# A causal attention layer between two feed-forward halves: the mean taken out of y instead of out of the weights, and pair 0's projections begun in the last feed-forward chunk

### What does this kernel compute?

```python
def _layernorm(x, eps=1e-5):
    m, v = mean(x), var(x)
    return (x - m) / sqrt(v + eps)

def attn(x):                                     # 16 heads of 64, causal
    q, k, v = x @ Q_w + Q_b, x @ K_w + K_b, x @ V_w + V_b
    scores = softmax(where(causal, -1e5, q @ k.T / 8))
    return (scores @ v) @ O_w + O_b

def ffn(x):                                      # 1024 -> 256 -> 4096 -> 256 -> 1024
    return gelu((x @ U1) @ V1 + b1) @ U2 @ V2 + b2

# x: [8, 2048, 1024] float32, one batch element for each core
x = x + 0.5 * ffn(layernorm(x))
x = x + attn(layernorm(x))
x = x + 0.5 * ffn(layernorm(x))
```

### What does the change do?

The mean of a chunk is kept as float32 (`mean2`, copied from PSUM by ScalarE); VectorE makes `xc = x - mean` for two feature tiles at a time and then `y = xc * rstd`, also for two. For the last chunk GpSimd makes two of the four pieces of `xc`, VectorE scales all four, and a projection waits for each quarter of y instead of all of it. The centering of the weights is gone, so a weight is ready when GpSimd has cast it. Pair 0's weights are loaded and cast during chunks 1 and 2 (through buffers of their own, `wst0`), and V for key tiles 0 to 3 and most of 4 and 5 and q and k of chunks 0 and 1 are put between the steps of the last chunk, two units a step (a unit is one q or k matmul or two V matmuls). Behind the steps the order is new: q and k of chunk 2, V tiles and the norm's statistics stand between one another, ScalarE squares x itself, the Ln table is loaded by a `warm` activation ahead of the chain, and q and k of chunk 2 and q of chunk 3 are evacuated by ScalarE. The rates at which the windows pull their units are lowered by the centering's share.

```diff
@@ -143,6 +145,10 @@
     pb = at("pb", [2, 2, TC], BF16, R_QK + 4 * KB)
     qm = at("qm", [2, 2, TC], BF16, R_QK + 8 * KB)
     sq1 = at("sq1", [NM, TC], BF16, R_W + 8 * KB)
+    mean2 = at("mean2", [TC], F32, R_V + 12 * KB)
+    xc = at("xc", [2, 2, TC], F32, R_V + 14 * KB)
+    xcl = at("xcl", [2, 2, TC], F32, R_W + 8 * KB)
+    wst0 = at("wst0", [3, NM, 128], F32, R_V)
 
...
 
-    def qk_units(p, which, ch, q="dve"):
-        b = main_bank()
+    def qk_units(p, which, ch, q="dve", b=None):
+        b = main_bank() if b is None else b
         for k in range(NM):
             do("qk", p, which, ch, k, b, q)
             yield
 
-    def v_units(gr, kt0):
-        b = main_bank()
+    def v_units(gr, kt0, b=None):
+        b = main_bank() if b is None else b
         for u in range(8):
             do("v", gr, kt0, u, b)
             yield
...
         do("bound_out", p, side_bank())
         yield
 
-    def center_units(pieces):
-        do("center", tuple(pieces), side_bank())
-        yield
-        yield
-
-    def qk_pieces(p):
-        return [("q", p), ("k", p)]
-
-    def v_pieces(gr):
-        return [("v", gr, 0), ("v", gr, 1)]
-
-    def mid(p, main, which):
-        for u, _ in enumerate(main, 1):
-            yield
-            if u == 4:
-                for w, ch in which:
-                    yield from norm_units(p, w, ch)
-
-    def go(units):
-        for _ in units:
+    def go(units, n=None):
+        for _ in islice(units, n):
             pass
 
...
@@ -281,7 +269,7 @@
     put(0, 31, "cast_v2")
     for c in range(1, NCH):
         for m in range(8):
-            put(c, 3 + (3 * m) // 2, "tile", 1, c - 1, m, (7, 5, 6)[m % 3])
+            put(c, 3 + (3 * m) // 2, "tile", 1, c - 1, m, (7, 5, 6)[m % 3] if c < NCH - 1 else (7, 5)[m % 2])
             if m % 2:
                 put(c, 3 + (3 * m) // 2, "prep", 2, c - 1, m // 2)
         put(c, 17, "stat", 2, c - 1, 7, 5)
@@ -290,55 +278,93 @@
                 put(c, 14 + i, "prep", 1, c + 1, i)
             put(c, 20, "stat", 1, c + 1, 6, 7)
         put(c, 23, "break1", c, 5, 6)
-        for m in range(8):
-            put(c, 26 + (3 * m) // 4, "scale", c - 1, m)
+        for i in range(2):
+            put(c, 21 + i, "center", c - 1, i)
+        for i in range(4):
+            put(c, 26 + (3 * i) // 2, "scale", c - 1, i)
+            if i < 2:
+                put(c, 26 + (3 * i) // 2, "center", c - 1, i + 2)
     put(1, 9, "keep")
-    put(1, 20, "v_ones", 0)
-    put(2, 18, "v_ones", 1)
+    put(1, 20, "load_vb", 0)
+    put(1, 20, "load_cf")
+    for w in range(2):
+        put(1, 20, "load_qk", 0, w)
+        put(2, 1 + w, "cast_qk", 0, w)
+    for j in range(2):
+        put(1, 20, "load_v", 0, j)
+        put(2, 6 + 3 * j, "cast_v", 0, j)
+    put(2, 14, "v_ones", 0)
     put(2, 20, "q_zeros", 1)
-    put(3, 1, "load_qk", 0, 0)
-    put(3, 1, "load_qk", 0, 1)
-    put(3, 1, "load_vb", 0)
-    put(3, 1, "load_cf")
-    for w in range(2):
-        put(3, 6 + w, "cast_qk", 0, w)
-    put(3, 14, "go", lambda: center_units(qk_pieces(0)))
-    for j in range(2):
-        put(3, 14, "load_v", 0, j)
-        put(3, 20, "cast_v", 0, j)
-    put(3, 22, "go", lambda: center_units(v_pieces(0)))
-    for kt in (0, 2):
-        put(3, 23, "go", lambda kt=kt: v_units(0, kt))
-    for w in range(2):
-        put(3, 24, "load_qk", 1, w)
+
+    def fill(s, n, units, each=2):
+
+        for k in range(n):
+            put(3, s + k, "go", units, each)
+
+    fill(1, 4, v_units(0, 0, 6))
+    fill(6, 4, v_units(0, 2, 6))
+    fill(11, 4, qk_units(0, 0, 0, b=6))
+    fill(16, 4, qk_units(0, 1, 0, b=6))
+    put(3, 20, "norm", 0, 0, 0, 5)
+    fill(21, 4, qk_units(0, 0, 1, b=7))
+    put(3, 24, "norm", 0, 1, 0, 5)
+    fill(25, 4, qk_units(0, 1, 1, b=6))
+    put(3, 29, "norm", 0, 0, 1, 5)
+    v4 = v_units(0, 4, 7)
+    fill(32, 1, v4, 4)
+    fill(33, 1, v4, 3)
     ffn_steps(1)
-    do("q_zeros", 0)
-
-
-
-    go(qk_units(0, 0, 0))
+
+
+
+    k2, v6, v8 = qk_units(0, 1, 2, "act", 6), v_units(0, 6, 5), v_units(0, 8, 7)
+    do("warm")
+    go(v4)
+    go(k2, 4)
     for m in range(NM):
-        do("tile", 1, 3, m, (5, 3, 4, 0, 1, 2)[m % 6])
+        do("tile", 1, 3, m, (3, 4, 0)[m % 3])
         if m % 2:
             do("prep", 2, 3, m // 2)
-    for kt in (4, 6, 8):
-        go(v_units(0, kt))
-    do("stat", 2, 3, 5, 3)
+        if m == 1:
+            go(k2)
+    do("norm", 0, 1, 1, 7)
+    go(v6, 2)
+    for i in range(4):
+        do("last_sum", i, 1, 2)
+        if i < 3:
+            go(v6, 2)
+    do("stat_mean_sq", 2, 3)
+    do("stat_var", 2, 3)
+    for i in range(4):
+        do("center", 3, i)
     do("root2")
-    go(qk_units(0, 1, 0, "act"))
-    go(mid(0, qk_units(0, 0, 1), [(0, 0)]))
-    for m in range(NM):
-        do("scale", 3, m)
-    go(mid(0, qk_units(0, 1, 1, "act"), [(1, 0)]))
-    go(mid(0, qk_units(0, 0, 2), [(0, 1)]))
-    go(mid(0, qk_units(0, 1, 2, "act"), [(1, 1)]))
-    go(mid(0, v_units(0, 10), [(0, 2)]))
-    go(mid(0, qk_units(0, 0, 3), [(1, 2)]))
-    go(qk_units(0, 1, 3, "act"))
-    go(mid(0, v_units(0, 12), [(0, 3)]))
-    go(mid(0, v_units(0, 14), [(1, 3)]))
+    for i in range(4):
+        do("scale", 3, i)
+    go(v6)
+    go(v8)
+    go(qk_units(0, 0, 2, "act", 6))
+    v10 = v_units(0, 10, 3)
+    q3, k3 = qk_units(0, 0, 3, "act", 4), qk_units(0, 1, 3, "dve", 0)
+    for i in range(4):
+        go(v10, 2)
+        go(q3, 2)
+        go(k3, 2)
+        if i == 0:
+            do("norm", 0, 1, 2, 1)
+        elif i == 2:
+            do("norm", 0, 0, 2, 2)
+    do("q_zeros", 0)
+    do("v_ones", 1)
+    for w in range(2):
+        do("load_qk", 1, w)
+    go(v_units(0, 12, 6))
+    do("norm", 0, 1, 3, 5)
+    v14 = v_units(0, 14, 7)
+    go(v14, 4)
+    do("norm", 0, 0, 3, 1)
     do("bound", 0)
-    go(bound_units(0))
+    go(v14)
+    do("bound_out", 0, 6)
 
 
 
@@ -370,10 +396,7 @@
         if gr < 4:
             side[9] = last_norm()
             side[10] = bound_units(p + 1)
-            if more:
-                side[11] = center_units(qk_pieces(p + 2))
         if new:
-            side[3] = center_units(v_pieces(gr))
             after[1] = [("cast_v", gr, j) for j in range(2)]
         if more:
             after[4] = [("load_qk", p + 2, 0)]
@@ -384,7 +407,6 @@
             for w in range(2):
                 do("cast_qk", 1, w)
             yield
-            yield from center_units(qk_pieces(1))
         if new:
             do("load_vb", gr)
             for j in range(2):
@@ -402,8 +424,6 @@
             yield
             yield
             yield from bound_units(p + 1)
-            if more:
-                yield from center_units(qk_pieces(p + 2))
 
     def window7():
         for m in range(NM):
@@ -462,9 +482,9 @@
                 do(*hooks[p, k])
             do("s", i)
             if p == 0:
-                want = (1 if k == 0 else 0 if k < 4 else (k - 3) * 115 / 36)
+                want = (1 if k == 0 else 0 if k < 4 else (k - 3) * 109 / 36)
             elif p < NP - 2:
-                want = (k + 1) * (96 + 9 + 2 + (2 if p % 2 == 0 else 0)) / 39.5
+                want = (k + 1) * (96 + 9) / 39.5
             elif p == NP - 2:
                 want = (k + 1) * 78 / 39.5
             else:
...
@@ -567,7 +585,13 @@
         return root.at((3, c))
 
     def qk_made(p, which, ch):
-        return (k_act if which == 1 and p == 0 else qk_dve).at((p, which, ch))
+        return (qk_act if BY_ACT[p, which, ch] else qk_dve).at((p, which, ch))
+
+    def centered(c, i):
+
+        if c == NCH - 1 and i >= 2:
+            return x_centered_pool.at((c, i)), xcl[:, i - 2]
+        return x_centered.at((c, i)), xc[:, i % 2]
 
     def pt_made(i):
         return (masked if steps[i][3] >= steps[i][4] - 2 else exped).at(i)
@@ -586,6 +610,14 @@
     STG_CAST = {"u1": u1_ready, "v1": v1_cast, "u2": u2_cast, "v2": v2_cast}
     PIECE = {("q", p): (0, wqk[:, 0]) for p in range(NP)} | {("k", p): (1, wqk[:, 1]) for p in range(NP)} | {
         ("v", gr, j): (j, wvb[:, :, 128 * j:128 * (j + 1)]) for gr in range(4) for j in range(2)}
+    EARLY = {("q", 0): 0, ("k", 0): 1, ("v", 0, 0): 2, ("v", 0, 1): 0}
+
+    def staged_weight(key):
+
+        if key in EARLY:
+            return wst0[:, EARLY[key]], ld_wst0[EARLY[key]]
+        return wst[:, PIECE[key][0]], ld_wst[PIECE[key][0]]
+
     FFN = {1: (u1b, v1b, u2b, v2b, hb, pb, qm), 3: (u1c, v1c, u2c, v2c, hb2, pb2, qm2)}
 
 
...
+            elif name == "last_sum":
+                i, b1, b2 = a
+                key = 2, NCH - 1
+                if i == 0:
+                    bank(b1)
+                    bank(b2)
+                w.wait_ge(*xb_made(*key, i))
+                for k in (2 * i, 2 * i + 1):
+                    mm = e.matmul(ps[:, b1, :], ones, yb[:, NCH - 1, k, :], start=(k == 0), stop=(k == NM - 1))
+                if i == 3:
+                    mm.then_inc(*mean_mm.mark(key))
+                w.wait_ge(*sq_made(*key, i))
```

(193 more changed lines are left out.)

1 line of the change is left out of this document (removed).

### What did one profiled run look like?

How to read it: one execution, slowest core, us unless ns; L and a number is a source line. 1 busy time by engine, 2 the same in 40 slices (tenths; PEclk the granted TensorE clock), 3 DMA queues, 4 the chain that set the end, 5 groups by cost and what they waited for, 6 DMA issues and landing times.

```text
span 919.2 us, 14059 instructions; the slowest of 8 cores (914.6 to 919.2 us)
## 1 busy us (share of the span) xinstructions
PE 834.1 (91%) x4245; PEld 407.7 (44%) x4328; DVE 432.4 (47%) x643; ACT 630.5 (69%) x792; POOL 196.7 (21%) x207
## 2 busy tenths in 40 slices
PE   4899999887779999999999999989698989999997
PEld 1334444443435546455464554644243434444442
DVE  2247474465456464755547555454434340133222
ACT  2765757542358788888888888899854616766764
POOL 0114051332121222312123121221214130030200
PEclk9999999998899999999999999999899999999999
DMA  8895005210011100201003010010550000021022
GB/s 262 251 330 217 1 2 63 65 28 0 12 46 47 46 1 1 69 36 47 1 2 84 21 47 1 1 71 0 159 162 1 1 24 1 3 90 68 26 92 92
DMA packets 17208, 56.79 MB, mean 62 GB/s; under 512 B 2032, under 2 KB 3312, under 8 KB 16624
## 3 DMA queue, kind: packets, MB, share of 16 engines
q1 hardware_dynamic: 17136, 55.88, 20.1%
HBM read 42.24 MB, written 13.63 MB: 61 GB/s over the span
## 4 chain that ended last, share of the span: by engine, by line
PE 73%; DVE 8%; issue 7%; ACT 6%; DMA 3%; SPq 1%; DVEq 0%; POOL 0%; ACTq 0%; another core or an unknown queue 0%; POOLq 0%
PE ps L802 12%; PE ps L819 11%; PE ps L686 10%; PE ps L751 8%; PE ps L782 6%; PE ps L830 5%; PE ps L670 5%; PE ps L671 4%; PE ps L608 4%; DVE QZ L1119 3%; PE ps L619 2%; DMA stg<-v 2%; ACT pt L943 2%; ACT LR L963 1%; PE ps L760 1%
## 5 line engine op out<-in xcount | busy, mean ns | idle before, releaser
L943 ACT ACTIVATE pt<-ps,small 128x1024 bf16<-128x1024 f32 x320 | 322.7, 1026 | 88.6 <-PE ps L802 80.5
L877 ACT ACTIVATE hb<-ps,cols 128x512 bf16<-128x512 f32 x256 | 173.2, 687 | 82.6 <-PE ps L671 79.8
L819 PE MATMUL ps<-pt,V 128*128 128x512 bf16 (+3 forms) x631 | 171.3, 353 | 8.6 <-DVE attn L1177 7.1
L802 PE MATMUL ps<-QZ,KM 128*128 128x512 bf16 (+3 forms) x620 | 168.7, 352 | 10.7 <-ACT pt L943 6.3
L1275 POOL TENSOR_TENSOR pt<-pt,cb 128x256 bf16<-128x256 bf16 x128 | 86.4, 681 | 387.1 <-ACT pt L943 386.3
L751 PE MATMUL ps<-yb,wqk 128*128 128x512 bf16 x496 | 145.4, 387 | 4.7 <-DVE small L1141 3.7
L819 PEld LDWEIGHTS ps<-pt,V 128*128 128x128 bf16 x640 | 60.3, 99 | 74.5 <-issue 18.3
L802 PEld LDWEIGHTS ps<-QZ,KM 128*128 128x128 bf16 x640 | 61.0, 99 | 67.8 <-issue 21.4
L686 PE MATMUL ps<-hb,u2b 128*128 128x512 bf16 x249 | 74.0, 379 | 2.6 <-ACT hb L877 2.2
L686 PE MATMUL ps<-hb,u2c 128*128 128x512 bf16 x250 | 74.2, 379 | 2.3 <-ACT hb L877 1.6
L782 PE MATMUL ps<-wvb,yb 128*128 128x256 bf16 x512 | 70.9, 272 | 4.0 <-issue 3.5
(11 more groups left out here) (108 smaller groups left out, 875.4 us busy)
## 6 DMA issues: line engine op xcount, KB each, us to landing
x<-x SPq DMA_DIRECT2D x16, 512.0 KB, 12.8
out<-x SPq DMA_DIRECT2D x32, 256.0 KB, 2.1
stg<-u SPq DMA_DIRECT2D x10, 512.0 KB, 12.0
stg<-v SPq DMA_DIRECT2D x10, 512.0 KB, 11.7
wst<-wq SPq DMA_DIRECT2D x8, 512.0 KB, 3.5
wst<-wk SPq DMA_DIRECT2D x8, 512.0 KB, 5.4
wst<-wv SPq DMA_DIRECT2D x8, 512.0 KB, 6.3
wos<-wo SPq DMA_DIRECT2D x8, 512.0 KB, 4.3
```

Of the source, the lines that this page charges most:

```text
L802: mm = e.matmul(ps[:, 2 * sl + j, lo:TC], KM[s][:, 128 * kt:128 * (kt + 1)], QZ[s][:, h, TC * c + lo:TC * (c + 1)], start=True, stop=True)
L819: mm = e.matmul(ps[:, b, lo:TC], V[gr % 2][:, kt, pr, 64 * h:64 * h + 128], pt[:, i % 4, j, lo:TC], start=(kt == 0), stop=(kt == 4 * c + 3 ...
L877: e.activation(FFN[n][4][:, g % 4, :], ps[:, g % 3, :], AF.Gelu_apprx_tanh, bias=cols[:, C_B1 + fc:C_B1 + fc + 1]).then_inc(*gelu.mark((n, ...
L943: e.activation(pt[:, i % 4, :, lo:TC], ps[:, 2 * (i % 2):2 * (i % 2) + 2, lo:TC], AF.Exp, bias=nbias[:, 2 * (p % 2) + h:2 * (p % 2) + h + ...
```

### How fast was the old version?

| | us |
|---|---|
| time, median of 3 runs | 921.26 |
| lowest, highest | 920.04, 923.81 |
| the profiled execution's own time | 920.77 |
| its span on the slowest core (core 2) | 919.2 |
| spans of the eight cores | 914.6 to 919.2 |

### What was expected?

The prediction took TensorE to bound the kernel on both sides of the change, in the last chunk's steps and the attention windows. Its sum was 921.3 - 7 - 9 - 2 = 903 us, range 893 to 914.

### Faster or slower?

Change in run time: +0.84%.

The changed kernel takes 929.92 us (median of 4 runs, 928.12 to 930.25) against 921.52 us for the kernel before in the same comparison: a ratio of 1.0084, 95% interval 1.006 to 1.0107, so about 8 us slower. Its profiled execution has spans of 922.0 to 928.6 us on the eight cores, against 914.6 to 919.2 before.

What follows compares the result with a forecast made beforehand.

Steps and rivals of the forecast that it cites:

- TensorE is the limit in the windows, so removing 8.8 us of its work gives 7 us.: Attention windows: ten groups of centering matmuls removed, about 8.8 us of TensorE, counted as a gain of 7 us.
- the middle: Stretch from 192 to 246 us, between the last chunk's steps and the attention windows: a net gain of about 9 us.
- the clock and the table load 2 more: Same stretch: the early table load and a granted clock back near 1.0 give perhaps 2 us more.
- The last chunk's steps: Projections moved here, about 8.5 us of TensorE, fill 3.9 us of idle time; the stage grows by some 4 to 5 us.
- The stretch behind the steps: After the last chunk's steps: about 27 us of matmuls and some 9 us of waits, 36 to 37 instead of 50.
- The subtraction of the mean costs VectorE 1.2 us a piece, and in the last chunk V units stand on TensorE meanwhile.: Added on VectorE: 16 pieces at about 1.2 us, nearly all where it is half busy; only the last chunk's near the path.
- The strongest way to end slower: VectorE's last-chunk load delays banks, FFN steps and projections; middle loses its gain, windows give nothing: about 928 us; slower 0.04.

### Why was the prediction wrong?

I forecast 903 us and a gain of 2%; the kernel took 929.9 us, 0.8% more than before.

**The main cause** is one matmul that comes a step later in each of five windows. With the centering gone, the change also lowered the rate at which the windows pull projection matmuls between attention steps, from 107 or 109 to 105 units for 39.5 steps. By rounding, the last matmul of q of chunk 1 falls one step later. Its evacuation on VectorE (the copy of q out of PSUM) then stands behind an attention multiply that waits for ScalarE, starts 2 us later, and the matmul that sums q's squares for the norm, which has kept its place in TensorE's order, makes TensorE wait 2.4 to 3.5 us instead of 0.4. In most of these windows the granted clock falls to 1.2 GHz during or just behind the wait. What that adds is read from two windows of the slowest core with the same plan and the same wait of 2.44 us: 61.5 us with the fall and 59.4 without it, so about 2 us, and about as much is lost to the wait itself. Together windows 1 to 5 lose 3 to 6 us each, 22.1 us in all. It is shown from both sides: with only that matmul put back in its step the changed kernel took 906.1 us (one execution) and its five windows 286.4 us instead of 307.0; with the rate at 105.5 it took 902 to 903.5 us; and the kernel before, with nothing changed but the rate of 105, took 947.0 us instead of about 921. Two rivals are smaller. With GpSimd's weight casts moved away from the squares the five windows still took 305.4 us, and with the multiply moved behind the evacuation, the matmul left late, the kernel still took 926.5 us.

**"TensorE is the limit in the windows, so removing 8.8 us of its work gives 7 us."** This step failed. The work did go, but instead of gaining, windows 1 to 5 took 22.1 us more. I priced matmuls and put the change of order at nothing without a reason: I had the diff's line with the new rate in front of me and took no account of it. In the trace of before TensorE was already held at two of these norm matmuls in each window, 0.7 us at that of chunk 0 and 0.4 us at that of chunk 1. That says that the chain from evacuation over squares to norm matmul had no slack there, and the runs agree: the evacuation of chunk 1 started 2.06 us later and the wait grew by 2.04 us. The size of the term itself was not too high. Seven of the ten groups of centering matmuls lie in windows 1 to 5, at 0.89 us about 6.2 us; with the old rates put back these windows took 280.2 us against 284.9 before, a gain of 4.7 us, and at 105.5 of 3.2 us. The other three groups are in window 0, which fell by 7.7 us: there the centering of pair 1's weights on VectorE had also kept the scores waiting for 2.8 us, and the clock had been low. With the old rates the whole kernel took 903.3 us (one execution), the very number that I forecast. Its parts were others, 12.4 us from windows 0 to 5 and 8.1 from the middle where I had said 7 and 11, with some 2 us lost again behind them, so that it comes out so exactly is luck.

**"The middle gives 9 us, and the clock and the table load 2 more."** Right in direction and too high in size: from the start of the last chunk's steps to window 0 the kernel gained 10.3 - 2.2 = 8.1 us. The last chunk's steps grew by 2.2 us, where I had said 4 to 5: I had left the 1.8 us of centering that went from there out of that sum, and with them it gives 2.8. The stretch behind the steps took 42.1 us, where I had said 36 to 37. That was 27 us of matmuls and 9 of waits, and the first number was summed wrong: TensorE was busy 42.3 us from 192 to 246 us before, less the 8.5 us moved ahead that is 33.8, of which only 2 to 4 us lie in the steps themselves. On the slowest core of the changed kernel the stretch holds 31.8 us of matmuls and 10.7 us of waits, one of them of 5.1 us:

```profile
196.90:239.60 42.70, 31.81 (x179) 17.87 (x177) 31.59 (x41) 13.15 (x19) 15.20 (x9) 0.92 0.08 27
```

The table load of 1.28 us did leave the chain, but the clock did not recover (0.91 and 0.90 in two stretches of the slowest core).

**"The subtraction of the mean costs VectorE 1.2 us a piece, and in the last chunk V units stand on TensorE meanwhile."** True of 11 of the 14 pieces on VectorE, whose median is 1.225 us. One took 2.06 us, and the two of the last chunk took 3.35 us each, while GpSimd made its own two pieces:

```profile
L1151 DVE TENSOR_TENSOR xc<-x,mean x14: 1214/1225/3354, 93.5 to 219.0; 128x1024 f32<-128x1024 f32 x14
...
L1286 POOL TENSOR_TENSOR xcl<-x,mean x2: 2352/2832/3313, 215.7 to 218.0; 128x1024 f32<-128x1024 f32 x2
```

That is the subtraction over the whole changed kernel (ns min/median/max), first VectorE's, then GpSimd's. The timeline behind the last chunk, VectorE's two pieces and the scaling behind them, then GpSimd's two:

```profile
215.74 6.63 DVE L1151 TENSOR_TENSOR xc<-x,mean 128x1024 f32<-128x1024 f32 x2
222.29 2.35 DVE L1142 TENSOR_TENSOR yb<-xc,rstd 128x1024 bf16<-128x1024 f32 x2
...
215.65 5.63 POOL L1286 TENSOR_TENSOR xcl<-x,mean 128x1024 f32<-128x1024 f32 x2 [5.44 <-ACT mean L890]
```

And TensorE's longest wait between 148 and 240 us, for that y:

```profile
PE ps L789 <- DVE yb L1142: 5.1, 1, 5.1
```

The reciprocal root was ready at 217.4 us, so y waited for the subtractions alone: at 1.22 us a piece it would have started some 4 us earlier. The starts and durations fit two engines that take turns by whole instructions: GpSimd's first piece ends at 218.0 us, VectorE's first at 219.1, GpSimd's second at 221.3 and VectorE's second at 222.4, so 1.1 us for each of VectorE's turns and 2.2 to 2.4 for each of GpSimd's, and on all eight cores the four durations are the same within 0.02 us. By these numbers the split seems to have gained nothing: an estimate for all four pieces on VectorE is 4 x 1.22 = 4.9 us, against 6.6 us here. That the two engines hold each other up is read from the trace alone; no run took GpSimd's pieces away. The Trainium skill, page "SBUF — State Buffer", section "Who interferes with whom", states that a VectorE instruction with two SBUF inputs contends with a GpSimd instruction that reads SBUF. The trace agrees: x and the mean both lie in SBUF, and the same instruction took 3.35 instead of 1.22 us.

**"The strongest way to end slower: VectorE in the last chunk, and windows that give nothing, 928 us."** The time was nearly met, the mechanism was not. The last chunk's steps grew by only 2.2 us with everything that was put into them, the middle kept 8.1 us of gain, and the windows did not merely give nothing: windows 1 to 5 took 22 us. That the time came near 928 us is luck.

### What carries over to other kernels?

When work is interleaved between steps by a rate, a new rate is a new order, and where an in-order engine sits at a rounding edge one instruction can be worth more than all the work removed: compare the two plans step by step around each wait that ends on a chain over two engines, before pricing the work. A small wait that recurs at the same place in each iteration (0.4 us here) marks a chain without slack. After removing work, try the old rate and half units around the new one instead of only recomputing it from the count: 105, 105.5 and 107/109 gave 929.9, 902 to 903.5 and 903.3 us.

### What did the runs show of the hardware?

- VectorE's elementwise operations on two SBUF tensors were slowed beside GpSimd instructions that also read SBUF: the float32 subtraction took 3.35 instead of 1.22 us, the squares of a 64x512 bf16 half up to 0.87 instead of 0.42 us beside a mask multiply and up to 1.2 us beside a weight cast. The evacuations from PSUM on VectorE kept 0.73 to 0.76 us beside the same GpSimd instructions, and beside GpSimd's memsets (221 to 225 us in the changed kernel) the scaling of y, with two SBUF inputs, kept 1.21 us.
- The waits of 2.2 to 3.5 us on TensorE were in most windows, not all, accompanied by a fall of the granted clock to 1.2 GHz, which began during the wait or within 1.1 us of its end. Over windows 1 to 5 of the eight cores of a profiled execution it fell in 34 of 40 in the changed kernel, in 34 of 40 with the multiply one step later, and in 15 of 40 in the kernel before at the rate of 105. In the kernel before, at the rate of 105.5 and with the one matmul moved, where no wait in these windows was over 1.4 us on the slowest core, it fell in none of the 40.
